# Expert-weight loads issued inside the rope attention, the fifth stage's front and the shared feed-forward

## The diff under test

The three blocks are taken out. A new method issues the loads of a list of experts, and three existing blocks get it as the sync engine's program: the block of the rope attention (experts 0 to 3 of the third stage), the block of the fifth stage's front (experts 0 to 2 of the seventh stage), and the block of the shared feed-forward, behind the store that is there already (experts 3 and 4). The number, the order and the size of the loads stay.

```diff
-def softmax_attention(tw, b, name, kind, wqkv, wproj, bproj, bqkv=None, adapter=None, rope=None):
+def softmax_attention(tw, b, name, kind, wqkv, wproj, bproj, bqkv=None, adapter=None, rope=None, fetch=None):
...
         block = ctx.enter_context(nc.Block())
+
+        if fetch is not None:
+            block.sync(fetch)
...
-def front(tw, m, name, wg, experts, pair=True):
+def front(tw, m, name, wg, experts, pair=True, fetch=None):
...
+        if fetch is not None:
+            block.sync(fetch)
...
+    def load(self, sp, experts):
+        for e in experts:
+            self.load_in(sp, e)
+            self.load_out(sp, e)
...
-def shared_ffn_and_choice(tw, m, name, win, wout, hidden, capacity, choice):
+def shared_ffn_and_choice(tw, m, name, win, wout, hidden, capacity, choice, fetch):
...
             sp.dma_start(choice.h_rows.rearrange("(t p) n -> p t n", p=P), m.h[:]).then_inc(choice.h_saved, 16)
+            fetch(sp)
...
             weights6.grow(tw, outer_sem, 2)
-            with nc.Block() as block:
-                @block.sync
-                def _(sp):
-                    for e in (3, 4):
-                        weights6.load_in(sp, e)
-                        weights6.load_out(sp, e)
...
-                shared_ffn_and_choice(tw, m, "L2_shared", w6[1], w6[2], 384, 100, choice)
+                shared_ffn_and_choice(tw, m, "L2_shared", w6[1], w6[2], 384, 100, choice, lambda sp: weights6.load(sp, (3, 4)))
...
-            softmax_attention(tw, b, "L0_attn", "rope", *w1, rope=rope)
+            softmax_attention(tw, b, "L0_attn", "rope", *w1, rope=rope, fetch=lambda sp: weights2.load(sp, range(4)))
...
-                front(tw, m, l, gate[0], 8)
+                front(tw, m, l, gate[0], 8, fetch=(lambda sp: weights6.load(sp, range(3))) if l == "L1_ffn" else None)
...
             weights2.grow(tw, outer_sem, 4)
-            with nc.Block() as block:
-                @block.sync
-                def _(sp):
-                    for e in range(4):
-                        weights2.load_in(sp, e)
-                        weights2.load_out(sp, e)
...
             weights6.grow(tw, outer_sem, 3)
-            with nc.Block() as block:
-                @block.sync
-                def _(sp):
-                    for e in range(3):
-                        weights6.load_in(sp, e)
-                        weights6.load_out(sp, e)
```

## The computation

```python
# layer "L0_ffn": 8 experts, 2 per token, capacity 1.2; layer "L2_ffn": 16 experts, each takes its own best tokens, plus a shared part
gate, value = silu(n[chosen] @ Wg[e]), n[chosen] @ Wu[e]
y[chosen] += weight[e] * ((gate * value) @ Wd[e])
...
# the shared part of L2_ffn
y = n + (silu(n @ Ws_g.T) * (n @ Ws_u.T)) @ Ws_d.T
...
# layer "L0_attn": rope attention, 12 heads of 16 over 25 tokens
q, k = rope(n @ Wq), rope(n @ Wkv)
y = n + softmax(q @ k.T * 0.25) @ v @ Wo
```

## The kernel as it stood

| | |
|---|---|
| median of 3 runs | 1366.1 us (1360.94 to 1372.89) |
| the profiled execution: its own time, its span | 1369.17 us, 1367.5 us |
| TensorE busy | 963.0 us (70%) |
| VectorE busy | 675.1 us (49%) |
| ScalarE busy | 432.3 us (32%) |
| GpSimd busy | 219.7 us (16%) |
| mean granted TensorE clock | 0.793 of full speed |

### One profiled run, no edit

One profiled execution on the slowest core, in us unless ns is written; L12 is line 12 of the kernel. 1 busy time (PEld: TensorE's weight loads), 2 busy tenths in 40 slices (PEclk: granted clock), 3 DMA queues, 4 the chain that ended last, 5 costly groups with the idle time before them and its releaser, 6 DMA issues. The chain is left out here.

```text
span 1367.5 us, 26288 instructions
## 1 busy us (share of the span) xinstructions
PE 963.0 (70%) x9931; PEld 776.8 (57%) x9931; DVE 675.1 (49%) x1535; ACT 432.3 (32%) x727; POOL 219.7 (16%) x238
## 2 busy tenths in 40 slices
PE   4847778772666559829888547868665999668494
PEld 1337677421333349727778536656534999656473
DVE  2649989624777343164554223645366111146354
ACT  0148888311333212122434312334210121123132
POOL 0143323101000124213111001010002232110100
PEclk9969999985555569966999757958576899859598
DMA  3334444445000257010000060000041798100000
GB/s 119 78 88 130 130 130 131 116 115 139 1 0 0 71 177 202 20 49 2 2 2 2 1 156 2 3 1 2 1 127 34 172 259 194 33 1 3 0 4 19
DMA packets 66324, 92.96 MB, mean 68 GB/s; under 512 B 18164, under 2 KB 53096, under 8 KB 66224
## 3 DMA queue, kind: packets, MB, share of 16 engines
q1 hardware_dynamic: 60720, 85.85, 23.4%
q0 software_dynamic: 5504, 5.70, 2.1%
HBM read 83.93 MB, written 8.12 MB: 67 GB/s over the span
## 5 line engine op out<-in xcount | busy, mean ns | idle before, releaser
L1742 PE MATMUL ps_rows<-stage_strip,stage_hat_y 128*128 128x168 f32 x800 | 134.0, 322 | 47.7 <-ACT stage_hat_y L1709 47.7
L1742 PEld LDWEIGHTS ps_rows<-stage_strip,stage_hat_y 128*128 128x128 f32 x800 | 123.9, 194 | 57.7 <-issue 29.6
L1773 DVE TENSOR_TENSOR stage_product<-ps_rows,stage_hat_x 128x504 f32<-128x504 f32 (+1 forms) x160 | 83.7, 586 | 21.6 <-PE ps_rows L1742 21.3
L1781 DVE TENSOR_REDUCE stage_samples<-stage_product 128x1680 f32 x40 | 76.1, 1903 | 8.5 <-DVE stage_product L1773 7.1
L2537 DVE TENSOR_TENSOR L_ffnhid<-L_ffnact_gate,L_ffnbank_u 128x300 f32<-128x300 f32 x32 | 14.9, 467 | 117.6 <-ACT L_ffnact_gate L2555 117.6
L1724 POOL TENSOR_TENSOR stage_hat_x<-stage_pos_xT,stage_w_window_x 128x280 f32<-128x280 f32 x80 | 53.6, 692 | 113.9 <-DVE stage_product L1773 112.1
L1704 ACT ACTIVATE stage_hat_y<-stage_hat_y,stage_w_minus_row 128x1280 f32<-128x1280 f32 x40 | 54.5, 1362 | 42.1 <-DMA stage_hat_y<-places_y 42.0
L1547 PE MATMUL ps_conv<-stage_w_offset_w,stage_patches 128*100 128x512 f32 x96 | 44.8, 619 | 17.2 <-DMA stage_patches<-in_patchesT 17.2
L1132 PE MATMUL L_attnbank_q<-L_attnhT,L_attnwq 97*128 97x200 f32 x192 | 47.6, 399 | 5.9 <-DVE L_attnqT L1295 5.5
L1709 ACT ACTIVATE stage_hat_y<-stage_hat_y 128x1280 f32<-128x1280 f32 x40 | 50.1, 1254 | 0.0
L1132 PEld LDWEIGHTS L_attnbank_q<-L_attnhT,L_attnwq 97*128 97x128 f32 x192 | 40.2, 230 | 9.1 <-issue 8.3
(11 more groups left out here) (419 smaller groups left out, 2254.9 us busy)
## 6 DMA issues: line engine op xcount, KB each, us to landing
stage_hat_y<-places_y SPq DMA_DIRECT2D x160, 110.0 KB
L_ffn_win<-in_L_ffn_Win SPq DMA_DIRECT2D x10, 1152.0 KB
stage_L_ffn_win<-in_L_ffn_Win SPq DMA_DIRECT2D x6, 1152.0 KB, 9.5
L_ffnranks<-stage_ranks SPq DMA_DIRECT2D x16, 400.0 KB
L_ffn_win<-in_L_ffn_Win SPq DMA_DIRECT2D x8, 768.0 KB
L_ffn_wout<-in_L_ffn_Wout SPq DMA_DIRECT2D x10, 576.0 KB
stage_strip<-in_strips SPq DMA_DIRECT2D x160, 23.5 KB
stage_L_ffn_wout<-in_L_ffn_Wout SPq DMA_DIRECT2D x6, 576.0 KB, 7.0
```

The source lines that it names most:

```text
L1742: mm = nc.tensor.matmul(ps[:, p % 2, h, bank, at * cols:(at + 1) * cols], hat_y[:, p, g, h * P:(h + 1) * P], rhs.rearrange("q j c x -> q ( ...
L1773: last = nc.vector.tensor_tensor(split(product[:, p % 2, h, patches[0] * cols:(patches[-1] + 1) * cols]), split(ps[:, p % 2, h, bank, 0:le ...
L1781: nc.vector.tensor_reduce(into, by_window, AX_X, ALU.add).then_inc(s["summed"], 1)
```

## Forecast, written ahead of the run

The prediction took the kernel to be bound there by its blocks' order, every engine waiting at each block's end. Savings of 6.6, 8.2 and 2.6 us sum to 17.4 us, with added issuing hidden, giving 1349 us, between 1339 and 1361.

## On the chip

Faster: a run takes 1.2% less time than it did.

The changed kernel takes 1350.33 us (median of 17 runs, 1338.76 to 1356.95) beside 1366.1 us for the kernel before: ratio 0.9877, 95% interval 0.9853 to 0.9901, so it is faster by 1.0 to 1.5%. The ratio is taken over fast executions alone; one of the kernel before, of 2562.29 us, is not among them. The profiled execution after is the fastest of the 17: 1338.76 us, span 1337.1 us, mean granted TensorE clock 0.806.

The account below looks back on a forecast made before the run.

Parts of the forecast that it names:

- 6.6 and 2.6 us: Before the rope attention and before the shared feed-forward: stretches that only the requests fill, 6.6 us and 2.6 us, go.
- 8.2 us: Before the fifth stage's front: VectorE idle 9.44 us, against 1.19 in the seventh stage's front, so 8.2 us go.
- the engines stop while the requests are issued: At three blocks holding only the sync engine's load requests: all five engines stop during issuing; 17.4 us in sum.
- The strongest way to the other side: Front and attention: queue traffic slows issuing, holding the front's last barrier by over 17.4 us; about 1380 us; slower 0.04.
- The forecast's condition: Fifth stage's front: its issuing, under 8.2 us, is hidden beside a front that lasts over 10 us.
- needed a stage or more later: At all three places: the transfers are not waited for there, being needed a stage or more later.
- nearly the same time: At the moved loads: the transfers start at nearly the same absolute time as before the change.
- the side that had the chance of 0.63: Whole kernel: faster by over 1% with 0.63, beside within 1% with 0.33 and slower by over 1% with 0.04.

## Looking back

### Why the prediction was right

The main cause of the gain is that three blocks in which only the sync engine worked no longer stop the other four engines: the stops at the three places fell from 8.07, 9.44 and 3.08 us to 1.53, 1.24 and 0.47 us, 17.35 us together, and the kernel went from 1366.1 to 1350.33 us. With three blocks put back that made no request but were held by GpSimd for about as long (stops of 19.88 us), the kernel took 1365.02 us beside 1364.45 for the kernel before: the whole gain was gone, though the loads stayed in their new places.

- **The terms.** The forecast took 6.6 and 2.6 us from the times between the first request and the next block's first instruction, and 8.2 us from the idle time of VectorE ahead of two fronts, one with such a block before it and one without. Measured were 6.54, 2.61 and 8.20. The comparison of one line in two places of the trace before (9.44 against 1.19 us) thus gave what the change itself gave. With the fifth stage's block put back alone the stop there was 9.37 us and the kernel took 1354.66 us.
- **The cost is the requests, not the blocks.** The forecast said that the engines stop while the requests are issued. With three empty blocks in the old places the stops grew by 0.33, 0.33 and 0.43 us only, and the kernel took 1347.82 us beside 1364.45 for before: 1.1 of the 17.35 us belong to the blocks and, by subtraction, 16.3 to the requests in them.
- **Issuing is hidden beside work.** The fifth stage's six requests run from 779.22 to 787.08 us, beside the stage's front (normalize, transpose, gate logits), which lasts from 779.27 to 789.85. They take 7.86 us, as in their own block before (792.95 to 800.74, 7.79 us). The strongest way to the other side, that traffic beside the front or the attention slows the issuing until it holds the block's end, to about 1380 us, did not happen. Some slowing there was: the four requests behind the store in the shared feed-forward took 3.29 us (969.06 to 972.35) where they took 2.20 before (993.96 to 996.16), and the eight in the attention 6.17 us where they took 5.84. It cost nothing that shows, since the shared feed-forward runs for over 50 us and the attention for over 100. The forecast's condition, a host block longer than the issuing, is real: with the same requests in the gate block behind the front, whose work takes about 6 us, 2.01 us of the issuing stuck out.
- **The transfers are not waited for.** The forecast said that they are needed a stage or more later. The third stage's first weights are requested at 312.31 us and its first matrix product that reads such weights starts at 488.3 us. For the experts 3 and 4 of the seventh stage the forecast was inexact: they are requested and used in that same stage, from 969.06 us on, while its first expert product starts at 1027.9 us; their matrices landed a median of 12.7 and 13.6 us after the request, before that product. Nor did the transfers start at nearly the same time: those of the attention start 5.6 us later than before (312.31 against 306.71), since the requests now stand behind the clearing of the attention's buffers. The loads start at another point of the program than before, and that is worth nothing measurable: with the stops restored and the loads left beside the work, the ratio to before was 0.9994 (0.9962 to 1.0027).
- **The time.** 1349 was forecast and 1350.33 measured, inside 1339 to 1361; the ratio, 0.9877, lies on the side that had the chance of 0.63, and its interval, 1.0 to 1.5% faster, ends at that side's bound of 1%. That the miss is only 1.3 us is in part luck: single executions of the changed kernel spread over 18 us, and the medians fell by 15.8 us where the stops fell by 17.35.

The Trainium skill, page "Perfetto Trace Analysis", section "DMA Instruction — HWDGE (DVE, Sync)", says that the profile's span of a request covers the sequencer's part and the making of descriptors, not the moving of data. The trace agrees: the fifth stage's requests show 0.34 to 3.69 us each, while landing took a median of 13.4 us for the input weights and 15.0 us for the output weights. The requests' own span is the part that stopped the engines.

The page "DMA: Bandwidth & Descriptors" of the Trainium skill, section "Rules for kernel authors", advises to issue a load early, compute, and wait late. The kernel before issued early and waited late, and still paid 17.35 us at the three places, since nothing computed while it issued.

### What to carry to other kernels

A block, or any stretch between two points at which all engines meet, that holds only load requests costs its whole issuing time, even if nobody waits for the data: here about 16 us for 18 requests. Give the requests to an engine that is free inside a block that has work anyway. Choose a host block that lasts longer than the issuing, here 10 us of front for 8 us of requests; in a block of about 6 us the rest of 2 us stuck out. To price such a stop before changing anything, look for the same line elsewhere in the trace without the stop ahead of it and subtract the idle times.

### What the runs showed of the hardware that was not expected

The requests of one row do not take the same time each. In the kernel before, the first of the fifth stage's six took 0.34 us and the sixth 3.62 us, for half as many bytes (576 against 1152 KB); of the eight ahead of the attention the seventh took 2.21 us and the eighth 0.52 again:

```profile
309.78 2.21 SPq L2390 DMA_DIRECT2D L_ffn_win<-in_L_ffn_Win  x1
312.03 0.52 SPq L2394 DMA_DIRECT2D L_ffn_wout<-in_L_ffn_W  x1
...
797.12 3.62 SPq L2394 DMA_DIRECT2D L_ffn_wout<-in_L_ffn_Wout  x1
```

The sixth took as long beside the front (3.69 us) and beside the gate (3.80 us). So the length of a block of requests is not their number times the first one's time. What makes a request long is not shown.

The time of the same work varies with the granted clock of TensorE. The fifth and sixth stage took 178.25 us at a mean of 0.76 in the changed kernel and 182.78 us at 0.72 with the three empty blocks, where the stop ahead of them differed by only 0.33 us. With a stop of over 9 us ahead of them they took 181.64 to 183.89 us at 0.71 to 0.73, in three kernels. With these few profiles it stays open whether the stop has a part in that. In every stop the clock is at 0.50, the lower level of 1.2 GHz.

The fourth stage took 188.62 to 189.31 us in all five kernels that carry the change, whole or in part, and 193.56 us in the one profile of the kernel before, so the traces alone do not tell whether that one execution was slow or the moved requests helped. The times do, within their interval: with the stops restored and the requests left in their new places the kernel took 1365.02 us beside 1364.45 (0.38% faster to 0.27% slower). The mean granted clock says the same: it was 0.798 over 19 executions of the kernel before and 0.801 over 17 of the changed one, and an estimate that only takes 17.35 us at 0.50 out of the former gives 0.802. So the 13 us by which the two profiled spans differ beyond the stops are not shown to belong to the change: the profiled execution after was the fastest of its 17, which span 18 us by themselves, and the medians differ by 15.8 us, near the stops' 17.35. What sets the clock from run to run in these stretches stays open.
